# Weaving the last token group's attention and routing between shared expert tiles in a ViT mixture-of-experts layer

### What does this kernel compute?

```python
h = einsum("bnd,de->bne", patches(x), W)                      # 128 images x 16 tokens, 768 -> 192
q, k, v = split_heads(h @ w_q), ...                           # 12 heads of 64
attn = softmax(q @ k.T / 8)                                   # within an image
h = layernorm(h + (attn @ v) @ w_o + b_o)
scores = xf @ gate_w + gate_b; scores[:, 0] = -1e9
topv, topi = top_k(softmax(scores), 3)                        # weights of the routed experts
combine[t, topi] += topv; combine[:, 0] += 1.0
u = gelu(einsum("td,edh->eth", xf, fc1_w) + fc1_b)            # 192 -> 384
u = (u - mean) * rsqrt(var + eps) * ln_w + ln_b
y = einsum("eth,ehd->etd", u, fc2_w) + fc2_b                  # 384 -> 192
out = layernorm(h + einsum("te,etd->td", combine, y))
```

### What was edited?

- At the start, the splitting of the q, k and v weights, before all on DVE, is shared with ACT and POOL, and PE multiplies a tile of zeros (`keep_busy`) between its first pieces of work.
- The first query product of each group issues the terms that need only the high part ahead of the wait for the low part.
- The last two groups' transposed x1 and the last but one projection get PSUM banks of their own (`p_t1`, `p_proj`).
- After the loop, and at its end, the pieces of the last group's scores, attention, projection, norm and routing stand in a new order among the pieces of the first shared tiles, on all engines.
- The reload of five experts' second weights is issued once the last embedding is done; before, it stood after the last q, k and v product.
- POOL's dispatch of a group within the loop is split in two or three parts.

```diff
-def pack_high(dve, w, raw):
-
-    dve.tensor_copy(w[:, 0, :], raw[:, 0, :])
-    dve.tensor_copy(w[0:H, 2, :], raw[0:H, 1, :])
-    return dve.tensor_copy(w[H:P, 3, :], raw[H:P, 1, :])
-
-
-def pack_low(dve, w, raw):
-
-    dve.tensor_tensor(w[:, 1, :], raw[:, 0, :], w[:, 0, :].bitcast(F32), ALU.subtract)
-    dve.tensor_tensor(w[H:P, 2, :], raw[H:P, 1, :], w[H:P, 3, :].bitcast(F32), ALU.subtract)
-    return dve.tensor_tensor(w[0:H, 3, :], raw[0:H, 1, :], w[0:H, 2, :].bitcast(F32), ALU.subtract)
+def pack_upper(eng, w, raw):
+
+    return eng.tensor_tensor(w[:, 1, :], raw[:, 0, :], w[:, 0, :].bitcast(F32), ALU.subtract)
+
+
+def pack_lower(dve, w, raw):
+
+    dve.tensor_tensor(w[0:H, 3, :], raw[0:H, 1, :], w[0:H, 2, :].bitcast(F32), ALU.subtract)
+    return dve.tensor_tensor(w[H:P, 2, :], raw[H:P, 1, :], w[H:P, 3, :].bitcast(F32), ALU.subtract)
 
 
 def done_of(kind, n):
...
+        p_proj = [p_o[:, 0:D]] * (NT - 2) + [p_qkv[1][:, 0:D], p_o[:, 0:D]]
+        p_t1 = [p_row[:, :]] * (NG - 2) + [p_qkv[1][:, :], p_o[:, 512:1024]]
...
+            sp.wait_ge(s_e, NG)
+            for e in range(3, 8):
+                load_kept2(e)
             sp.wait_ge(s_qkv, ITEMS * NG)
             sp.wait_ge(s_res, NG)
-            for e in range(3, 8):
+            for e in range(3, 10):
                 load_kept1(e)
-                load_kept2(e)
-            load_kept1(8)
-            load_kept1(9)
             load_kept_biases(0, 3, 10)
             sp.wait_ge(s_av, NT)
             for e in range(8, 13):
                 load_kept2(e)
                 if e >= 10:
                     load_kept1(e)
-            load_kept1(13)
             sp.wait_ge(s_o, NT)
-            for e in (14, 15):
+            for e in range(13, E):
                 load_kept1(e)
-            for e in (13, 14, 15):
                 load_kept2(e)
             load_kept_biases(1, 10, E)
             sp.wait_ge(s_fillrow, 1)
...
+            def pack_high(j):
+                w = wqkv[:, :, j * INNER:(j + 1) * INNER]
+                act.wait_ge(s_wraw[j], 16)
+                if j > 0:
+                    act.copy(w[H:P, 3, :], wraw[j][H:P, 1, :])
+                act.copy(w[:, 0, :], wraw[j][:, 0, :]).then_inc(s_packa, 1)
+
+            pack_high(0)
             copy_row(0)
             high0(0)
+            pack_high(1)
+            pack_high(2)
...
             r(dve.memset(x1lo[H:KB, 1, :].bitcast(F32), 1.0))
             for j in range(3):
                 w = wqkv[:, :, j * INNER:(j + 1) * INNER]
                 dve.wait_ge(s_wraw[j], 16)
-                pack_high(dve, w, wraw[j]).then_inc(s_packh, 1)
-                if j == 1:
+                last = dve.tensor_copy(w[0:H, 2, :], wraw[j][0:H, 1, :])
+                if j == 0:
+                    last = dve.tensor_copy(w[H:P, 3, :], wraw[j][H:P, 1, :])
+                last.then_inc(s_packh, 1)
+                dve.wait_ge(s_packh, j + 1)
+                if j > 0:
+                    dve.wait_ge(s_packa, j + 1)
+                    pack_upper(dve, w, wraw[j])
+                pack_lower(dve, w, wraw[j]).then_inc(s_packl, 1)
+                if j == 0:
                     low0(0)
-                dve.wait_ge(s_packh, j + 1)
-                pack_low(dve, w, wraw[j]).then_inc(s_packl, 1)
...
-            mask_scores(last, 0)
-            norm_rows(last - 1)
             sum_scores(last, 0)
             mask_scores(last, 1)
+            low(0)
+            norm_rows(last - 1)
+            sum_scores(last, 1)
+            turn_probs(last, 0)
             low1(last - 1)
-            step(-2)
-            turn_probs(last, 0)
-            sum_scores(last, 1)
-            route_weights(last - 2)
-            step(-1)
+            turn_probs(last, 1)
+            low(1)
+            moments(0)
             route_select(last - 1)
-            turn_probs(last, 1)
             route_order(last - 1)
-            step(0)
+            norm(0)
+            route_slots(last - 1)
+            route_count(last - 1)
+            low(2)
+            moments(1)
             add_residual(last, 0)
-            route_slots(last - 1)
-            step(1)
-            route_count(last - 1)
+            norm(1)
+            low(3)
             add_residual(last, 1)
             route_shift(last - 1)
+            moments(2)
             norm_rows(last)
-            step(2)
+            norm(2)
+            low(4)
+            moments(3)
+            route_weights(last - 2)
+            low1(last)
             step(3)
-            low1(last)
             expert_low(E - 2)
-            step(4)
             route_select(last)
             route_order(last)
+            step(4)
             route_count(last)
-            expert_low(E - 1)
+            route_slots(last)
+            table_tiles()
             step(5)
-            route_slots(last)
+            table_first()
             route_shift(last)
             step(6)
-            table_tiles()
+            table_experts()
             step(7)
-            table_first()
-            step(8)
-            table_experts()
             table_rows()
-            step(9)
-            for it in range(10, NS + 3):
+            expert_low(E - 1)
+            for it in range(8, NS + 3):
...
-                turn_rows(acc[:, GT * g_:GT * g_ + GT, :]).then_inc(s_t1, 1)
+                if g_ == NG - 2:
+                    pe.wait_ge(s_qevac, EVACS * NG)
+                if g_ == NG - 1:
+                    pe.wait_ge(s_ot, NT)
+                turn_rows(p_t1[g_], acc[:, GT * g_:GT * g_ + GT, :]).then_inc(s_t1, 1)
 
             def qkv(g_, item):
-                if item == 0:
-                    need(pe, s_hi0, g_ + 1)
-                    need(pe, s_lo0, g_ + 1)
 
                 done = [1, 2, 3, 5, 7, 9, 10, 11, 12, 13][(item - 2) % ITEMS]
                 need(pe, s_qevac, EVACS * (g_ if item >= 2 else g_ - 1) + done)
                 bank = p_qkv[item % 2]
-                if item < IC:
+                if item == 0:
+                    need(pe, s_hi0, g_ + 1)
+                    pairs = [(j, k, wqkv[:, k if k == 1 else 2 * (k // 2), j * P:(j + 1) * P], h0hi[:, k // 2, :])
+                             for j in range(2) for k in range(3)]
+                    lows = [(j, 2 * k, wqkv[:, 3 * k, j * P:(j + 1) * P], h0lo[:, k, :])
+                            for j in range(2) for k in range(2)]
+                    for j, k, w, x in pairs:
+                        pe.matmul(bank[:, j * GTOK:(j + 1) * GTOK], w, x, start=(j == 0 and k == 0), stop=False,
+                                  skip_group_check=True)
+                    need(pe, s_lo0, g_ + 1)
+                    for j, k, w, x in lows:
+                        mm = pe.matmul(bank[:, j * GTOK:(j + 1) * GTOK], w, x, start=False, stop=(k == 2),
+                                       skip_group_check=True)
+                elif item < IC:
                     for j in range(2):
...
+            def keep_busy(count):
+
+                for _ in range(count):
+                    pe.matmul(p_o[:, 512:512 + D], idle[:, 0:P], idle[:, :], start=True, stop=True)
+
+            pe.wait_ge(s_idle, 1)
+            keep_busy(7)
             pe.wait_ge(s_tokw, 16)
             embed(0)
+            keep_busy(2)
             pe.wait_ge(s_const, 16)
             transpose0(0)
+            keep_busy(3)
+            pe.wait_ge(s_packq, 1)
             for item in range(ITEMS):
                 pe.wait_ge(s_packl, min(3, 1 + item // (IC // 2)))
                 qkv(0, item)
...
+                if g_ == NG - 2:
+                    score(g_ + 1, 1)
                 qkv(g_ + 1, IC + 3)
 
             last = NG - 1
-            score(last, 1)
+            pe.wait_ge(s_lo1, last - 1)
+            turn_x(0)
+            keep_busy(4)
+            pe.wait_ge(s_qevac, EVACS * NG)
             transpose1(last - 1)
-            pe.wait_ge(s_lo1, last)
-            step(-2)
-            pe.wait_ge(s_qevac, EVACS * NG)
-            step(-1)
+            hidden(0)
+            turn_x(1)
+            attend(last, 0)
             router(last - 1)
-            attend(last, 0)
-            step(0)
+            hidden(1)
+            attend(last, 1)
+            turn_x(2)
+            ranks(last - 1)
             project(last, 0)
-            ranks(last - 1)
-            pe.wait_ge(s_soft, 3 * (NT - 1) + 1)
-            step(1)
-            attend(last, 1)
-            step(2)
+            turn_g(0)
+            hidden(2)
             project(last, 1)
+            turn_x(3)
+            turn_g(1)
+            pe.wait_ge(s_ln, 3 * (NT - 2) + 1)
+            outputs(0)
+            hidden(3)
+            turn_x(4)
+            transpose1(last)
             step(3)
-            pe.wait_ge(s_xl, 6)
-            transpose1(last)
-            pe.wait_ge(s_lo1, NG)
+            router(last)
             step(4)
-            router(last)
-            step(5)
             ranks(last)
             table_total()
-            step(6)
+            step(5)
```

(141 more changed lines are left out.)

### Where does the old version spend its time?

One profiled execution on the slowest core, in us unless ns is written; L12 is line 12 of the kernel. 1 busy time (PEld: TensorE's weight loads), 2 busy tenths in 40 slices (PEclk: granted clock), 3 DMA queues, 4 the chain that ended last, 5 costly groups with the idle time before them and its releaser, 6 DMA issues.

```text
span 513.2 us, 11867 instructions
## 1 busy us (share of the span) xinstructions
PE 429.6 (84%) x3676; PEld 405.3 (79%) x3676; DVE 341.7 (67%) x1071; ACT 285.0 (56%) x707; POOL 267.7 (52%) x383
## 2 busy tenths in 40 slices
PE   4788989999999999895967789988999999999000
PEld 4677989898989899885957689987999999998000
DVE  2926275665756574757666568769878888875891
ACT  1335363544526363633434468797778888887441
POOL 4102131343443526364563617877877888886671
PEclk9898999999999999996977989999999999999755
DMA  8702403134161705049995234522322333301921
GB/s 310 267 3 95 150 33 127 59 96 184 48 232 32 249 32 186 32 138 361 318 350 164 84 105 128 143 78 63 91 83 77 94 95 89 95 29 36 322 97 38
DMA packets 36954, 66.90 MB, mean 130 GB/s; under 512 B 5836, under 2 KB 24074, under 8 KB 36654
## 3 DMA queue, kind: packets, MB, share of 16 engines
q1 hardware_dynamic: 29502, 47.06, 29.6%
q0 software_dynamic: 5280, 11.12, 6.0%
q10 hardware_dynamic: 2112, 7.96, 3.9%
HBM read 45.42 MB, written 23.77 MB: 135 GB/s over the span
## 4 chain that ended last, share of the span: by engine, by line
PE 45%; issue 15%; POOL 14%; DVE 9%; ACT 8%; SPq 5%; DMA 3%; POOLq 0%; ACTq 0%; DVEq 0%
POOL routed L641 7%; PE p_qkv L1320 7%; PE p_o L1355 6%; PE p_qkv L1328 6%; PE p_o L1348 5%; PE p_row L1284 5%; PE p_qkv L1481 4%; PE p_o L1503 3%; ACT kT L754 3%; POOL ve L631 2%; PE p_lg L1370 2%; PE p_scb L1337 2%; DMA wbuf<-in_w_qkv 2%; PE p_row L1437 1%; SPq L503 1%
## 5 line engine op out<-in xcount | busy, mean ns | idle before, releaser
L641 POOL DMA_INDIRECT routed<-ysb,didx x62 | 77.7, 1253 | 15.4 <-issue 13.6
L1503 PE MATMUL p_o<-W,gT 128*128 (+1 forms) x420 | 80.0, 327 | 0.0
L1481 PE MATMUL p_qkv<-W,XH 128*128 (+1 forms) x234 | 75.3, 377 | 0.1
L818 ACT ACTIVATE gT<-p_scb,lnc 128x128 f32<-128x128 f32 x186 | 71.5, 460 | 1.0 <-PE p_scb L1488 1.0
L1320 PE MATMUL p_qkv<-h0hi,wqkv 128*128 128x256 f32 x288 | 60.8, 291 | 10.2 <-issue 6.0
L1503 PEld LDWEIGHTS p_o<-W,gT 128*128 128x128 f32 x420 | 67.1, 191 | 0.0
L1320 PEld LDWEIGHTS p_qkv<-h0hi,wqkv 128*128 128x128 f32 x288 | 49.2, 195 | 11.8 <-issue 11.0
L802 ACT ACTIVATE g<-p_qkv 128x384 f32<-128x384 f32 x78 | 38.4, 492 | 34.0 <-PE p_qkv L1481 33.9
L626 POOL DMA_INDIRECT slots<-acc,idx x48 | 48.8, 1017 | 13.1 <-issue 11.9
L1481 PE MATMUL p_qkv<-W,XL 128*128 (+3 forms) x156 | 54.2, 348 | 0.0
L1320 PE MATMUL p_qkv<-h0lo,wqkv 128*128 128x256 f32 x192 | 51.6, 286 | 0.0
(11 more groups left out here) (174 smaller groups left out, 993.7 us busy)
## 6 DMA issues: line engine op xcount, KB each, us to landing
xg<-slots SPq DMA_DIRECT2D x62, 130.0 KB, 2.1
kept<-W ACTq DMA_DIRECT2D x13, 576.0 KB, 5.8
W<-kept SPq DMA_DIRECT2D x13, 576.0 KB, 8.0
xin<-in_patches SPq DMA_DIRECT2D x16, 384.0 KB, 5.1
w1raw<-in_fc_w SPq DMA_DIRECT2D x16, 384.0 KB, 3.2
W<-in_fc_w SPq DMA_DIRECT2D x16, 288.0 KB, 8.1
ycomb<-routed SPq DMA_DIRECT2D x16, 288.0 KB, 6.2
slots<-in_spare SPq DMA_DIRECT2D x15, 130.0 KB, 2.4
```

Of the source, the lines that this page charges most:

```text
L641: pool.indirect_dma_start(Y, bass.IndirectOffsetOnAxis(ap=didx[i % NDI][:, 0:1], axis=0), ysb[i % NY][:, :], None, bounds_check=TRASH - 1, ...
L818: last = act.activation(gT[n % 2][:, cols], p_g[:, cols], ACT.Identity, bias=b, scale=w)
L1481: mm = pe.matmul(p_h[h_bank(n)], x, m, start=(k == 0), stop=(k == len(terms) - 1))
L1503: mm = pe.matmul(y, gT[n % 2][:, f * P:(f + 1) * P], c[:, f, :], start=(f == 0 and not last_shared), stop=(f == FC - 1))
```

### What were the times without the change?

| | before |
|---|---|
| device time, median of 3 (lowest to highest) | 514.92 us (513.26 to 516.21) |
| the profiled execution: its time / its span | 515.09 us / 513.2 us |
| PE busy | 429.6 us, 84% of the span |
| DVE busy | 341.7 us, 67% |
| ACT busy | 285.0 us, 56% |
| POOL busy | 267.7 us, 52% |
| mean granted TensorE clock | 0.935 of full |

### Did it help?

The edit saved 5.7% of the run time.

The kernel after the change takes 485.34 us (median of 4 runs, 484.57 to 486.01) against 514.89 us (median of 4, 513.26 to 516.21) for the one before: a ratio of 0.9427, 95% interval 0.9394 to 0.946. The span of the profiled execution fell from 513.2 to 484.2 us; PE is busy for 424.4 us of it, 88%.

A forecast was written before the change was run, and what follows sets the result against it. The prediction took PE, busy for 84% of the span, to bound the kernel. It took 3 us at the start, 5 in the loop and 12 after it from 515 us: 495 us, range 486 to 505.

The forecast's parts named there:

- The start: Before the loop: the first query product's 3.45 us wait for the low part shrinks, about 3 us back.
- The loop: Each group's first query product: high-part terms fill about 0.75 of 0.86 us idle, 5 us over seven groups.
- After the loop: From the loop to the routed tiles: shared pieces in the waits and own banks for x1 give 12 us.
- some 22: After the loop: PE's idle time, lower clock and wait for slots, of which 12 us were expected back.
- the clock: After the loop, in four windows: granted clock of 0.72 to 0.94 costs 5.3 us of 26.4 busy ones.
- the 3.11 us of waiting for the first routed tile's slots: At the first routed tile: routing finishes early enough that PE no longer waits 3.11 us for slots.
- The banks: After the loop: x1 gets banks of its own, counted within the 12 us without a separate size.
- The other side: After the loop: last softmax held behind shared pieces, routing ends 12 us later, 519 us; slower by over 0.5% 0.03.

### Why was the prediction right in its direction and wrong in its size?

The forecast was 495 us (486 to 505), as a sum of three gains: 3 us at the start, 5 in the loop, 12 after it. The kernel took 485.34 us. All three gains came, and each was larger; the steps for the loop and for the stretch after it failed.

**The main cause** of the 29.5 us is the stretch after the loop: with that part alone put back as it was (orders on all engines, shared banks, late reload), the kernel took 501.06 us, so it carries 15.7 us. What got shorter there is the way to the last group's slot numbers, which the last scatters into the table of routed tiles wait for: they were ready 47.2 us after the loop's last product before, 32.9 us after the change, and 47.2 us again with that part put back. The orders kept and only the banks shared again gave 492.02 us, and 40.5 us to the slot numbers: 9.0 us of the time come from the orders (with the early reload and four products of zeros), 6.7 us from the banks. With the reload alone put back the kernel took 486.92 us, a difference that the spread of its runs doesn't set apart from none.

**The start** was forecast at 3 us, because the first query product stood 3.45 us idle for the low part. It gave 3.7 us: the second embedding begins at 26.6 us instead of 30.3. The first query product begins 2.7 us earlier, at 14.18 us instead of 16.88; 0.5 us of that is the first weights' landing (9.38 us instead of 9.89), and PE now waits 1.65 us for packed weights. The other 1.0 us came from a term that the forecast didn't have: the granted clock was 1.00 from 10 to 20 us instead of 0.83. So the size held, in part by luck, and no run put the start alone back.

**The loop** was forecast at 5 us, for the 0.86 us that PE stood idle ahead of each group's first query product, and gave 10.1 (10.9 with the 0.9 us of score products that moved into it). This step failed, because it counted one gap of the two. The wait for the low part was sized rightly: with it alone put back the loop took 5.2 us more, 0.74 a group (the kernel took 491.34 us, 6.0 more, about 1 of them at the start). What the sum left out is the change that moves DVE's transposes of the first tile's probabilities ahead of the second tile's sums. PE had waited 0.44 us ahead of the attention product in six groups and 1.4 us in the first one. With the transposes alone put back, the kernel took 490.56 us: 5.2 us more, and the same waits, 2.7 + 1.4 us, came back. Another term was put at nothing: in the kernel before, the first group's attention product took 2.83 us behind its wait, with a granted clock of 0.86 from 40 to 50 us, and 1.53 us after the change, at 1.00. Which part of the change brought that clock back no run shows; it was 1.00 with either wait put back.

The profile puts the 0.44 us down to ACT's copies of k, which ended about then; the timelines of DVE and PE in the kernel before have the transposes running from 213.70 to 216.02 us and PE starting at 216.12:

```profile
213.70 2.32 DVE L972 STREAM_TRANSPOSE pT<-probs 32x384 f32<-32x384 f32 x4
...
216.12 1.53 PE L1348 MATMUL p_o<-pT,v 128*64 128x128 f32 x24 [0.44 <-ACT kT L754]
```

They stood behind two instructions that wait for ACT, and the prediction went by the name that the profile gave. The Trainium skill, in "Perfetto Trace Analysis", section "Identifying Dependency Chains", says to look at the semaphores that an instruction waits on. The trace agrees, by 216.02 against 216.12 us: the attention product waits for the transposes' semaphore, while the copies of k that the profile names belong to the next group and it doesn't wait for them.

**After the loop** 12 us were forecast, from "some 22" that idle time and clock cost, and the stretch shrank by 16.8 us (67.0 to 50.2). Two things were wrong in that step. The pool was too small. Idle time was nearly all in it (13.6 and 3.1 of the 18.0 us that PE's waits over the whole stretch come to, against 9.5 after), but the clock was priced in four of the seven windows from 230 to 297 us only. Two of the windows left out, with the clock as the last number but two:

```profile
240.00:250.00 10.00, 10.00 (x68) 9.63 (x68) 9.35 (x34) 3.71 (x6) 4.96 (x8) 0.74 1.04 362
...
280.00:290.00 10.00, 8.87 (x55) 7.50 (x53) 6.07 (x28) 4.81 (x13) 6.83 (x11) 0.86 0.24 82
```

By the forecast's own way of counting they hold some 4 us more. And the mechanism was only half right: the prediction had PE's own work set the time afterwards, with the 3.11 us of waiting for the first routed tile's slots gone. They are still 2.14 us, with 1.21 us more for the second tile's. What shrank is the routing chain of the last group. Its slot numbers were ready 47.2 us after the loop's end before and 32.9 us after (at 276.9 and 248.8 us), and the six scatters that follow were all issued within 14.3 and 9.5 us of that (the last begins at 291.2 and 258.4 us). The shared tiles fill the time of that chain, and as PE works in order their products also stand in it.

So the clock, which the forecast priced at 5.3 us, was worth nothing by itself in the new order: without the four products of zeros the granted clock fell to 0.84 and then to 0.51 in two windows of 10 us, the slot numbers came 2.8 us later, and the kernel took 484.65 us, no more. PE then just had no wait for slots. What the lower clock cost in the old order no run sets apart.

**The banks** the forecast named and gave no price. Shared again, they held PE for 1.79 and 1.53 us until DVE had read x1, and 2.58 us until it had read a shared tile's rows, and the cost was 6.7 us. The Trainium skill, in "PSUM — Partial Sum Buffer", section "PSUM bank collisions raise a hardware error", says that two engines may not access the same part of one bank at once and that the hardware doesn't make one of them wait. By that a program has to hold PE itself where a bank is shared, as this one does. No run here let two engines meet in a bank; the waits are what the trace shows.

**The other side**, 519 us, had in-order DVE and ACT hold the last softmax behind the shared tiles' pieces. The trace shows no such loss: with the pieces between, the last group's slot numbers come 14.3 us earlier after the loop's end.

**Given back**: 1.5 us. The routed tiles and the end take 218.1 us instead of 216.5. PE waits 1.21 us for the second routed tile's slots there, for which it didn't wait before. The clock is 0.83 from 270 to 280 us, but it was 0.83 at the same place before, from 290 to 300 us.

### What carries over to other kernels?

Where the list of waits names an engine whose instruction ended near that time, check what else the waiting instruction needs, and look for the operand that ended last: a gap of 0.44 us in six groups had the wrong name and stood behind two instructions that it didn't need. In a stretch where a chain crosses several engines, measure that chain from mark to mark (loop's end to slot numbers, to the last scatter, to the first fetch), and price fillers, clock and idle time of the busiest engine by what they do to it. Count a stretch in full before taking a share of it.

### What did the runs show of the hardware?

The granted clock differed between runs whose waits on PE hardly differ. In the changed kernel, with four products of zeros (1.47 us) behind the loop's end, it stayed at 1.00 up to 270 us. With the zeros left out PE idled 2.80 us in one piece there, and the clock was 0.84 in the next window, 1.00 again, and then 0.51, close to the lower level of 1.2 GHz, from 240 to 250 us, although PE was busy for 9.59 of these 10 us; an idle piece of 1.76 us stood ahead of that, as it did in the changed kernel, where 1.00 followed. And with the zeros kept and the reload put back, with the same idle pieces of 1.50 and 1.76 us, it was 0.85 from 220 to 230 us and 0.66 from 250 to 260. What tells these apart no run here shows, and these two kernels' times lie within 2 us of the changed kernel's.

The last scatter took 4.70 us to land on the chain of waits, though POOL was done with it in 1.18 us. It began in a window in which the DMA engines' share was 1.01. In the kernel before, the last scatter landed in 2.43 us, in a window with a share of 0.25.
